# Two DMA queues instead of one at the start of a two-layer transformer kernel

## The edit

SyncE keeps the condition, the sections, the weight pieces and the constants of the biases. ScalarE issues the four small constants (`fold`, `ident`, `bada`, `lnw`) and the first two tiles of x ahead of its first activation, and the other two tiles, the positions and the frequencies behind it. The dummies ahead of `rows 1` go from 15 to 8.

```diff
-BUSY = {("rows", 0): 6, ("rows", 1): 15, ("q", 0): 13, ("half0", 0): 10, ("qa", 0): 6, ("o1", 7): 6}
+BUSY = {("rows", 0): 6, ("rows", 1): 8, ("q", 0): 13, ("half0", 0): 10, ("qa", 0): 6, ("o1", 7): 6}
...
             @block.sync
             def _(sp):
-                def load_x(t):
-                    sp.dma_start(x[:, t, :], io["x"][t * P:(t + 1) * P, :]).then_inc(x_loaded[t], 16)
-
                 sp.dma_start(cond[:, :, :], io["condT"]).then_inc(cond_loaded, 16)
                 stream.load(sp, 0)
-                sp.dma_start(pos[:, :], io["posT"]).then_inc(angles_loaded, 16)
-                sp.dma_start(freq[:, :], io["freq"].partition_broadcast(P)).then_inc(angles_loaded, 16)
-                for dst, src in [(fold[:, :], io["fold"]), (ident[:, :], io["ident"]), (bada[:, :, :], io["badaF"]), (lnw[:, :, :], io["lnwF"])]:
-                    sp.dma_start(dst, src).then_inc(early_loaded, 16)
-                load_x(0)
-                load_x(1)
                 stream.load(sp, 1)
                 for n in qkv_pieces[:3]:
                     stream.load(sp, n)
-                load_x(2)
                 stream.load(sp, qkv_pieces[3])
-                load_x(3)
...
             @block.scalar
             def _(act):
+                def load_x(t):
+                    act.dma_start(x[:, t, :], io["x"][t * P:(t + 1) * P, :]).then_inc(x_loaded[t], 16)
+
...
+                for dst, src in [(fold[:, :], io["fold"]), (ident[:, :], io["ident"]), (bada[:, :, :], io["badaF"]), (lnw[:, :, :], io["lnwF"])]:
+                    act.dma_start(dst, src).then_inc(early_loaded, 16)
+                load_x(0)
+                load_x(1)
                 act.wait_ge(cond_loaded, 16)
                 act.activation(silu[:, :, :], cond[:, :, :], ACT.Silu).then_inc(silu_ready, 1)
+                load_x(2)
+                load_x(3)
+                act.dma_start(pos[:, :], io["posT"]).then_inc(angles_loaded, 16)
+                act.dma_start(freq[:, :], io["freq"].partition_broadcast(P)).then_inc(angles_loaded, 16)
                 act.wait_ge(early_loaded, 16 * 4)
                 load_table(ACT.Exp)
```

## What the kernel has to compute

```python
# layer 0 (16 heads of 32)
ada = (silu(cond) @ Wada.T + bada)            # gamma1, gamma2, scale1, scale2, shift1, shift2
h = layernorm(x) * (scale1 + 1.0) + shift1
q, k, v = split(h @ Wqkv.T + [q_bias, 0, v_bias])
q = q / norm(q) * exp(min(scale_mul_log, log(100)));  k = k / norm(k)
x = x + (softmax(q @ k.T) @ v @ Wproj.T + bproj) * gamma1
x = x + (gelu((layernorm(x) * (scale2 + 1.0) + shift2) @ Wfc1.T + bfc1) @ Wfc2.T + bfc2) * gamma2
# layer 1 (8 query heads, one key head, of 64, with rotary positions)
h = rms(x) * (ln1_w * (1 + cond @ ln1_tw.T))
q, k = rope(h @ Wq.T), rope(h @ Wk.T)
x = x + softmax(q @ k.T / 8) @ (h @ Wv.T) @ Wo.T
h = rms(x) * (ln2_w * (1 + cond @ ln2_tw.T))
x = x + (silu(h @ Wg.T) * (h @ Wu.T)) @ Wd.T
```

## The kernel as it stood

| what | before |
|---|---|
| time, median of 3 runs | 453.41 us (452.84 to 484.71) |
| span of the profiled execution, slowest core (core 6) | 452.8 us |
| its own spread over the 8 cores | 443.9 to 452.8 us |
| mean granted clock, core 6 | 0.970 |
| TensorE matmul busy | 421.4 us (93%) |
| VectorE, ScalarE, GpSimd busy | 258.5, 196.7, 97.4 us |
| moved by DMA | 40.97 MB, mean 90 GB/s |
| chain that ended last: TensorE, issue, DMA | 73%, 5%, 3% |

### Profiler output for the unedited kernel

The page is one execution under the profiler, slowest core; times in us unless marked ns, Lnnn a source line. Parts: engine busy times, 40 slices in busy tenths (PEclk is TensorE's granted clock), DMA queues, the critical chain, the costliest instruction groups (busy, mean ns, idle before and its releaser), DMA issues.

```text
span 452.8 us, 6491 instructions; the slowest of 8 cores (443.9 to 452.8 us)
## 1 busy us (share of the span) xinstructions
PE 421.4 (93%) x2380; PEld 333.6 (74%) x2380; DVE 258.5 (57%) x589; ACT 196.7 (43%) x423; POOL 97.4 (22%) x93
## 2 busy tenths in 40 slices
PE   5699997987979799999999988998999999999997
PEld 4598875765658788888887865667988888888885
DVE  0569699997876584543346777746354244244222
ACT  2155276785542394644301578721543242242220
POOL 0101235698351700000001456620000000000000
PEclk9779999996999899999999898999999999999999
DMA  5999582400001632222404130012231341330002
GB/s 150 309 210 142 157 260 115 141 1 1 2 1 38 242 93 94 93 94 69 137 2 145 44 108 33 1 48 76 68 107 47 123 122 51 108 93 1 0 0 93
DMA packets 12559, 40.97 MB, mean 90 GB/s; under 512 B 2288, under 2 KB 2544, under 8 KB 11504
## 3 DMA queue, kind: packets, MB, share of 16 engines
q1 hardware_dynamic: 12528, 40.56, 30.5%
HBM read 39.50 MB, written 1.05 MB: 90 GB/s over the span
## 4 chain that ended last, share of the span: by engine, by line
PE 73%; DVE 8%; POOL 5%; issue 5%; ACT 4%; DMA 3%; SPq 1%; POOLq 0%; DVEq 0%; ACTq 0%
PE psF L151 13%; PE psF L152 13%; PE psF L153 12%; PE psS L151 8%; PE psS L152 8%; PE psS L153 8%; DMA ring_section<-WadaT 3%; POOL prob_sb L448 2%; PE psF L789 2%; PE psF L742 2%; PE psF L354 1%; POOL x_sb L460 1%; PE psF L905 1%; PE psS L894 1%; PE psF L724 1%
## 5 line engine op out<-in xcount | busy, mean ns | idle before, releaser
L131 DVE TENSOR_TENSOR ring_low<-ring_raw,ring_high 128x1024 fp32r<-128x1024 f32 (+1 forms) x53 | 67.8, 1292 | 9.6 <-ACT ring_high L126 9.6
L448 POOL TENSOR_TENSOR prob_sb<-prob_sb,rd_sb 128x512 f32<-128x512 f32 x48 | 54.6, 1161 | 44.0 <-DVE rd_sb L1201 44.0
L152 PE MATMUL psF<-hl_sb,ring_high 128*128 128x512 f32 x160 | 63.3, 395 | 0.0
L153 PE MATMUL psF<-hh_sb,ring_low 128*128 128x512 f32 x160 | 63.2, 395 | 0.0
L151 PE MATMUL psF<-hh_sb,ring_high 128*128 128x512 f32 x160 | 63.1, 394 | 0.0
L126 ACT ACTIVATE ring_high<-ring_raw 128x1024 fp32r<-128x1024 f32 (+1 forms) x53 | 54.2, 1040 | 8.4 <-DMA ring_raw<-qkvT 8.4
L151 PE MATMUL psF<-ring_high,hh_sb 128*128 128x512 f32 (+1 forms) x112 | 45.0, 402 | 1.8 <-issue 1.0
L151 PE MATMUL psS<-ring_high,uh 128*128 128x512 f32 x112 | 44.3, 396 | 0.0
L153 PE MATMUL psS<-ring_high,ul 128*128 128x512 f32 x112 | 44.3, 396 | 0.0
L152 PE MATMUL psS<-ring_low,uh 128*128 128x512 f32 x112 | 44.3, 396 | 0.0
L437 POOL TENSOR_TENSOR rstd_sb<-var_sb,minus_half_sb 128x1 f32<-128x1 f32 x16 | 10.8, 675 | 155.2 <-DVE var_sb L1061 107.4
(11 more groups left out here) (144 smaller groups left out, 769.0 us busy)
## 6 DMA issues: line engine op xcount, KB each, us to landing
ring_section<-WadaT SPq DMA_DIRECT2D x6, 1024.0 KB, 10.0
ring_raw<-fc1T SPq DMA_DIRECT2D x8, 512.0 KB, 5.8
ring_raw<-fc2T SPq DMA_DIRECT2D x8, 512.0 KB, 5.9
ring_raw<-gateT SPq DMA_DIRECT2D x8, 512.0 KB, 4.3
ring_raw<-upT SPq DMA_DIRECT2D x8, 512.0 KB, 3.6
ring_raw<-downT SPq DMA_DIRECT2D x8, 512.0 KB, 3.5
ring_raw<-qkvT SPq DMA_DIRECT2D x6, 512.0 KB, 13.9
x_sb<-x SPq DMA_DIRECT2D x4, 256.0 KB, 11.4
```

Source lines behind the costliest of these rows:

```text
L131: dve.tensor_tensor(self.low[n % RING][:, 0:width], self.raw[n % RING][:, 0:width], self.high[n % RING][:, 0:width].bitcast(F32), ALU.subt ...
L152: pe.matmul(out, stat[0], mov[1], start=False, stop=False)
L153: return pe.matmul(out, stat[1], mov[0], start=False, stop=last)
L448: pool.tensor_tensor(p, p, rd[:, h % SLOTS, :].unsqueeze(2).to_broadcast([P, TB, L]), ALU.mult).then_inc(a.even_ready, 1)
```

## Forecast, written ahead of the run

The prediction took TensorE as the bound (93% busy), with the chain waiting for data in the first 28 us. 4.5 us off less 1 us given back made 3.5 us: 450.0 us, range 444.5 to 455.5 us.

## On the chip

Slower: a run takes 0.86% more time than it did.

The changed kernel takes 457.9 us (median of 9 runs, 456.44 to 466.96); the kernel before takes 455.18 us in the same comparison (9 runs), and the ratio of the two is 1.0086, with a 95% interval of 1.0051 to 1.0121. The change makes the kernel slower by about 3.9 us (0.0086 x 455).

What follows compares the result with a forecast made beforehand.

Steps and rivals of the forecast that it cites:

- The second section lands near 12 us instead of 17.1 us: Early transfers: issued some 4 us earlier, directly behind the first, the second section could land up to 5 us sooner.
- Seven fewer dummies cost nothing on the path: Ahead of the second section's products: seven fewer TensorE dummies cost nothing, since the wait for data follows them.
- 4.5 us come off the part of the chain ahead of the projections: Start of the kernel, up to the projections: the earlier second section shortens the chain by 4.5 us.
- the case in which x lands 4 us late and the time is 457 us: ScalarE's queue: x gets a fraction of the engines beside large pieces, transposes start at 24 us; about 457 us.
- The hole in the transfers at 5 to 10 us can be won: DMA at 5 to 10 us, share 0.43: only this hole can be won, 2.9 us; transfers later are nearly at their limit.
- The fourth qkv piece was awaited until 32.15 us, and can come only 3 us sooner, so 1 us is given back: At the qkv pieces: the fourth comes only some 3 us sooner, so waiting on pieces gives back 1 us.

## Looking back

### Why the prediction was wrong

450.0 us was forecast, in a range of 444.5 to 455.5 us, and 457.9 us was measured: slower, where faster was forecast.

The main cause: the first two tiles of x, moved to ScalarE's queue behind four small constants, arrive late, because the DMA engines serve the two queues in turn, and the turns of SyncE's queue behind its first, of 64 KB, are transfers of 512 KB or 1 MB. The sign of it: the second tile, sixth in its queue, landed at 22.3 us and the sixth transfer of the other queue, a qkv piece that nobody needed yet, at 22.2 us. The transposes that need this tile started at 25.0 us instead of 20.5 us on the slowest core. Two runs show it: with these two tiles put back into SyncE's queue the ratio to before is 0.9987 (0.9952 to 1.0023), and with them left where the change put them, but the qkv pieces of the other queue held back until they had arrived, it is 0.9973 (0.9937 to 1.0008), against 1.0086 (1.0051 to 1.0121) with the change.

The Trainium skill, "DMA: Bandwidth & Descriptors", section "Queues, rings and completion order", says that each DMA engine goes round the queues for which it has work, and drains a whole packet from one before it takes the next. The traces agree: a constant of 4 KB took 13.6 us from its issue, and one of 1 KB took 2.7 us as the first of its queue and, with the two tiles of x put ahead of it, 11.6 us as the third.

Step by step:

- "The second section lands near 12 us instead of 17.1 us": this held on the whole. It landed at 13.3 us, and TensorE did not wait for it.
- "Seven fewer dummies cost nothing on the path": this held here, where x ended the wait. The changed kernel with fifteen dummies gives no sign to the contrary: its ratio to before is 1.012 (1.0032 to 1.0208).
- "4.5 us come off the part of the chain ahead of the projections": this is the step that failed. It was worked out as if the next link, the normalised x, stayed where it was (16.88 us). It moved to 24.89 us. The prediction named that x now shares the engines, and even gave the case in which x lands 4 us late and the time is 457 us, but left that time outside its range; x became usable 8 us late (22.34 instead of 14.34 us for the second tile). The sum placed the second section by bytes, and no number in it stood for the order in which the two queues' transfers arrive. The 4.5 us were also more than the 2.9 us that the prediction itself said could be won. They came, with the other sign: 19.5 to 24.0 us for the median core.
- "The hole in the transfers at 5 to 10 us can be won": the hole was filled, without any use. The windows 5 to 10 us and 15 to 30 us of the changed kernel's slowest core (us, busy time of TensorE's matmuls, its weight loads, VectorE, ScalarE and GpSimd, granted clock, DMA share, GB/s) show it, against a share of 0.43 and 123 GB/s at 5 to 10 us before:

```profile
5.00:10.00 5.00, 3.33 (x16) 2.84 (x20) 0.00 (x0) 2.88 (x3) 0.00 (x0) 1.00 0.97 310
...
15.00:20.00 5.00, 1.02 (x8) 0.97 (x8) 1.92 (x6) 1.15 (x2) 0.55 (x1) 0.82 1.02 316
20.00:25.00 5.00, 0.00 (x0) 0.00 (x1) 2.14 (x7) 0.00 (x0) 0.79 (x1) 0.50 0.74 258
25.00:30.00 5.00, 4.97 (x24) 5.00 (x25) 3.22 (x7) 2.01 (x4) 0.00 (x0) 0.50 0.84 219
```

  The DMA engines are busy from 5 us on, but part of what they bring is qkv pieces that TensorE can't use before x is normalised and transposed: it has nothing at all to do between 20 and 25 us. From 15 to 20 us it worked 1.02 us and the granted clock was 0.82 in the mean; from 20 us on it was 0.50, 1.2 GHz, up to 30 us, so for the folds, transposes and dummies that follow. This is no new cost for this core, since before it was at 0.50 from 20 to 25 us as well. Of the four cores that before had full clock in the first four transposes, which then took 0.63 to 0.64 us instead of 1.09 us, two lost 2.5 and 2.6 us between transposes and softmax and two lost 0.2 and 0.4 us; the other four changed by -0.3 to 0.5 us. The 0.8 us that the medians lose there go with this; no run tested it alone.
- "The fourth qkv piece was awaited until 32.15 us, and can come only 3 us sooner, so 1 us is given back": the row was misread. That split is of the fifth piece. ScalarE had split the fourth by 28.55 us; VectorE made its low part only at 31.03 us, behind the wait for the constants of the scales, which ended with the mask:

```profile
30.93 0.17 DVE L1044 TENSOR_SCALAR sm_sb<-sm_sb 128x16 f32<-128x16 f32 x1 [1.88 <-DMA mask_sb<-mask]
```

  The 1 us was also too small. With the two tiles of x put back into SyncE's queue, or the qkv pieces held back, the transposes of the median core started 1.7 to 2.1 us earlier than before, and its first softmax only 0 to 0.5 us earlier. With the tiles put back, TensorE waited up to 2.3 us for the modulated x, which VectorE and ScalarE make only after they have split the first qkv piece, and on one core 1.98 us for the piece behind the mask. So in these runs most or all of an earlier start was given back, and the gain would have been less than forecast even with x in time.

### What to carry to other kernels

Before a transfer moves to a second queue, list both queues transfer by transfer and let them take turns: what is needed first must be among the first in its own queue, and may not be paired with large pieces that nobody needs yet. A small transfer is not quick because it is small: in the changed kernel each one landed with the transfer that had the same place in the other queue, up to 1 MB large. And where two links of a chain arrive close together (here the section at 17.1 us and the normalised x at 16.9 us, with the first qkv piece and the mask behind them), moving one forward is worth at most the distance to the next, and what is moved back for it counts in full.

### What the runs showed of the hardware

- In the changed kernel the n-th transfer of one queue landed with the n-th of the other, whatever their sizes: on the slowest core 64 KB with 1 MB (9.6 and 9.0 us), 12 KB with 1 MB (13.3 and 13.3 us), 4 KB with 512 KB (15.7 and 15.6 us), 256 KB with 512 KB (17.9 and 17.8 us, 22.3 and 22.2 us). With the first two tiles of x put back into SyncE's queue the pairs are looser: the constant of 4 KB landed at 12.2 us and the tile at its place in the other queue at 10.8 us.
- A transfer of 1 KB took 2.7 us from issue to landing as the first in its queue, and 11.6 us behind two tiles of 256 KB, each time beside a queue with the condition (64 KB) first and pieces of 1 MB behind it.
- Issues stretched as transfers piled up: ScalarE's two issues of x took 2.36 us in the changed kernel, where the ones ahead took 0.40 to 0.45 us each. They stand ahead of its first activation, so that silu moved from 2.65 to 6.30 us. It cost nothing that shows: with the qkv pieces held back silu was still at 6.00 us on the slowest core, and the ratio to before 0.9973 (0.9937 to 1.0008).
- Filling the DMA engines is no gain by itself: their share rose from 0.43 to 0.97 between 5 and 10 us, and the kernel became slower.
